# The gated layer's banks for the filling bodies, and the last layer inside the loop's last four bodies

## The diff under test

There are two parts. In the filling bodies, the attention's projections of groups 0 to 2 go to `a_ps` and the wide products of the edge layer of groups 0 to 4 to `gate_ps`; the filling bodies get an order of their own on DVE, POOL, ACT and PE (`fill`), and body 0 begins on PE with a wait for both. The last layer's block is gone. Its groups are worked at places of the bodies 14 to 17: counting nine places per body from body 14, the sums of group c stand at `LAST_PLACES[c]`, the norm's statistics three places ahead, the rows two places ahead, and the output one place behind. So seven groups have their sums in bodies 14 and 15, eight in body 16 and one in body 17. The last layer uses `side_ps` and buffers that other layers have finished with; the low part of its rows is written by POOL and no longer by DVE.

```diff
+LAST_PLACES = [3, 5, 7, 10, 12, 14, 16] + list(range(18, 26)) + [31]
 
...
     def from_group(self, first):
         return self.within(first, GROUPS)
+
+
+class Last:
+
+    def __init__(self, body, place):
+        def at(p):
+            return [At(0, c) for c in range(GROUPS) if LAST_PLACES[c] == p]
+        p = (body - LAST_BODY) * 9 + place
+        self.stats, self.rows, self.sums, self.out = at(p + 3), at(p + 2), at(p), at(p - 1)
 
 
...
-        front_ps = side_ps[:, 2:4, :]
         edge_ps = side_ps[:, 0, :].rearrange("p (b n) -> p b n", b=GROUP)
-        wide_ps = side_ps[:, 2:4, :].rearrange("p c t -> p (c t)").rearrange("p (b f) -> p b f", b=GROUP)
+
+        def front_of(at):
+            return a_ps if at.ahead_of(3) else side_ps[:, 2:4, :]
+
+        def wide_of(at):
+            banks = gate_ps if at.ahead_of(5) else side_ps[:, 2:4, :]
+            return banks[:].rearrange("p c t -> p (c t)").rearrange("p (b f) -> p b f", b=GROUP)
 
...
+            def last(now, place):
+                if now.last[place]:
+                    for at in now.last[place].out:
+                        sp.wait_ge(conv_x_ready, (at.index + 1) * 2)
+                        sp.dma_start(dram["out"].rearrange("b n d -> n b d")[:, group(at.index), :],
+                                     k.x[:, group(at.index), :]).then_inc(stored, 16)
 
...
+            def last(now, place):
+                if not now.last[place]:
+                    return
+                for at in now.last[place].stats:
+                    dve.wait_ge(x_done, (at.index + 1) * CHUNKS)
+                    if at.index > 0:
+                        dve.wait_ge(conv.moments_ready, at.index * GROUP)
+                    for b in range(GROUP):
+                        stats(conv, at, b)
+                    moments(conv, at)
+                for at in now.last[place].out:
+                    dve.wait_ge(conv_biased, at.index + 1)
+                    for i in range(2):
+                        dve.wait_ge(conv_y_ready, at.index * 2 + i + 1)
+                        xh = k.x[:, bass.ds(at.index * GROUP + 2 * i, 2), :]
+                        dve.tensor_tensor(xh, xh, last_ps[:, 2 * i:2 * i + 2, :], ALU.add).then_inc(conv_x_ready, 1)
+                for at in now.last[place].sums:
+                    for c in range(CHUNKS):
+                        dve.wait_ge(conv_a_hi, at.index * CHUNKS + c + 1)
+                        dve.tensor_tensor(conv_aT[at.parity][:, LO, c, :], sum_ps[:, c, :], conv_aT[at.parity][:, HI, c, :],
+                                          ALU.subtract).then_inc(conv_a_lo, 1)
+
...
+            def last(now, place):
+                if not now.last[place]:
+                    return
+                for at in now.last[place].stats:
+                    rstd(conv, at)
+                for at in now.last[place].rows:
+                    pool.wait_ge(conv.rows_hi, at.index + 1)
+                    pool.tensor_tensor(conv_rows[at.parity][:, LO], conv_full[:], conv_rows[at.parity][:, HI],
+                                       ALU.subtract).then_inc(conv.rows_lo, 1)
+                    xg = k.x[:, group(at.index), :]
+                    pool.tensor_tensor(xg, xg, k.conv_bias[:].broadcast_to([P, GROUP, FEATURES]), ALU.add).then_inc(conv_biased, 1)
+
...
+            def last(now, place):
+                if not now.last[place]:
+                    return
+                for at in now.last[place].sums:
+                    if at.index == 0:
+                        act.wait_ge(v_ready, GROUPS * 2)
+                        act.wait_ge(scores_ready, GRAPHS)
+                    if at.index > 1:
+                        act.wait_ge(conv_y_ready, (at.index - 1) * 2)
+                    for c in range(CHUNKS):
+                        act.wait_ge(conv_a_ready, at.index * CHUNKS + c + 1)
+                        act.copy(conv_aT[at.parity][:, HI, c, :], sum_ps[:, c, :]).then_inc(conv_a_hi, 1)
+                for at in now.last[place].rows:
+                    act.wait_ge(conv.rstd_step, (at.index + 1) * 4)
+                    if at.index == 0:
+                        act.wait_ge(gat_done, GROUPS)
+                        act.wait_ge(mixed_in, GROUPS * 2)
+                        act.wait_ge(att_hT_in, GROUPS * HT_DMAS)
+                    act.wait_ge(conv.rows_lo, at.index)
+                    for b in range(GROUP):
+                        act.activation(conv_full[:, b, :], k.x[:, at.index * GROUP + b, :], ACT.Relu,
+                                       scale=conv.rstd[:, b:b + 1], bias=conv.neg_mean[:, b:b + 1]).then_inc(conv.full_ready, 1)
+                    act.wait_ge(conv.full_ready, (at.index + 1) * GROUP)
+                    if at.index > 1:
+                        act.wait_ge(conv_a_ready, (at.index - 1) * CHUNKS)
+                    act.copy(conv_rows[at.parity][:, HI], conv_full[:]).then_inc(conv.rows_hi, 1)
+
...
-                    pe.wait_ge(v_lo, (x.at.index + 1) * CHUNKS)
+                    if not now.filling:
+                        pe.wait_ge(v_lo, (x.at.index + 1) * CHUNKS)
                 if now.mid and i == 0:
                     pe.wait_ge(edge_ready, now.mid.index + 1)
-                if now.mid and i == 1:
+                if now.mid and i == 1 and not now.filling:
                     pe.wait_ge(wh_lo, (now.mid.index + 1) * 2)
-                if i > 1 and now.front:
+                if i > 1 and now.front and not now.filling:
                     pe.wait_ge((q_lo, k_lo)[i - 2], (now.front.index + 1) * CHUNKS)
                 if x.after(3):
                     pe.wait_ge(mixed_ready, x.at.index * GROUP + (i - 2))
@@ -1394,30 +1651,58 @@
...
+            def fill(now, i):
+                f = now.front
+                if now.mid and i == 0:
+                    transformed(now.mid)
+                if f and i == 1:
+                    pe.wait_ge(att_hT_in, (f.index + 1) * HT_DMAS)
+                    if f.from_group(1):
+                        pe.wait_ge(v_lo, f.index * CHUNKS)
+                    project(f, "q", q_ready)
+                if f and i == 2:
+                    pe.wait_ge(q_lo, (f.index + 1) * CHUNKS)
+                    project(f, "k", k_ready)
+                if now.mid and i == 3:
+                    mix_edges(now.mid)
+                mix_and_close(now, i)
+                if now.fresh and i == 4:
+                    if now.mixing(3):
+                        pe.wait_ge(mixed_ready, now.mixing(3).n + 1)
+                    edges(now.fresh)
+                if f and i == 4:
+                    pe.wait_ge(k_lo, (f.index + 1) * CHUNKS)
+                    project_v(f)
...
+            def last(now, place):
+                for at in now.last[place].out:
+                    pe.wait_ge(conv_a_lo, (at.index + 1) * CHUNKS)
+                    pe.wait_ge(conv_x_ready, at.index * 2)
+                    if now.late:
+                        i = (place - 1) // 2
+                        pe.wait_ge(mixed_ready, now.mixing(min(i, 1)).n + 1)
+                        pe.wait_ge(x_ready, now.closing(i).n + 1)
+                    for b in range(GROUP):
+                        last = product(pe, last_ps[:, b, :], lambda a, c: conv_aT[at.parity][:, a, c, nodes(b)],
+                                       lambda m, c: k.w[:, m, SPLIT["conv"] + c, :])
+                        if b % 2:
+                            last.then_inc(conv_y_ready, 1)
+                for at in now.last[place].sums:
+                    pe.wait_ge(conv.rows_lo, at.index + 1)
+                    pe.wait_ge(conv_a_lo, at.index * CHUNKS)
+                    pe.wait_ge(masked, GRAPHS * 2)
+                    for c in range(CHUNKS):
+                        for b in range(GROUP):
+                            last = product(pe, sum_ps[:, c, nodes(b)], lambda a, i: conv_rows[at.parity][:, a, b, half(c)],
+                                           lambda m, i: k.adjT[:, m, :], chunks=1)
+                        last.then_inc(conv_a_ready, 1)
+
             def body(now):
+                if now.opening:
+                    pe.wait_ge(y_ready, 5 * GROUP)
+                    pe.wait_ge(v_lo, 3 * CHUNKS)
...
+                        if now.last[p]:
+                            last(now, p)
...
-        for layer in (graph_layers, conv_layer):
-            layer(nc, sem, dram, k)
+        graph_layers(nc, sem, dram, k)
```

More of the change, by code:

```diff
@@ L475, in __init__ @@
                 self.mid = one(g.shift(5))
+                self.opening = isinstance(g.index, int) and g.index == 0
+                tail = isinstance(g.index, int) and g.index >= LAST_BODY
+                self.last = [Last(g.index, place) if tail else None for place in range(9)]
                 self.filling = isinstance(g.index, int) and g.index < 0
@@ L784, in renorm, with fill @@
                     stats(gru, now.late, b)
-            def body(now):
-                step, before = now.steps[0], now.before[0]
-                if now.fresh and now.filling:
```

(73 more changed lines are left out.)

326 lines of the change are left out of this document (157 added, 169 removed).

## What the kernel has to compute

```python
h = relu(layernorm(x)); x = x + gat(h, W, a, beta, adj)      # edge softmax, one head
h = relu(layernorm(x)); x = x + attention(h, adj, q k v o)   # 8 heads, masked by adj
h = relu(layernorm(x)); x = x + gated(h, adj, w3 u3 w4 w5 u5)  # 3 steps of a gated unit:
#   a = adj @ h; z, r = sigmoid(a W + h U + b); hv = tanh(a W5 + (r * h) U5 + b); h = (1 - z) h + z hv
h = relu(layernorm(x)); x = x + (adj @ h) @ weight + bias    # the last layer
```

## Baseline

| what | value |
|---|---|
| median of 3 runs | 1413.4 us |
| the profiled execution, its own time | 1417.67 us |
| its span in the trace | 1415.8 us |
| PE busy | 1166.2 us, 82% |
| DVE, ACT, POOL busy | 65%, 66%, 62% |
| granted TensorE clock, mean | 0.947 |
| first matmul of the gated layer | at 243.3 us |
| first operation of the last layer on the chain of waits | at 1306.89 us |
| last entry of the chain of waits (x_res) | at 1411.61 us |

### One profiled run, no edit

One profiled execution on the slowest core, in us unless ns is written; L12 is line 12 of the kernel. 1 busy time (PEld: TensorE's weight loads), 2 busy tenths in 40 slices (PEclk: granted clock), 3 DMA queues, 4 the chain that ended last, 5 costly groups with the idle time before them and its releaser, 6 DMA issues. The chain is left out here.

```text
span 1415.8 us, 29786 instructions
## 1 busy us (share of the span) xinstructions
PE 1166.2 (82%) x10214; PEld 687.6 (49%) x10214; DVE 927.2 (65%) x2743; ACT 938.4 (66%) x1931; POOL 875.5 (62%) x843
## 2 busy tenths in 40 slices
PE   0335555699999999989999999999999999985576
PEld 0223334364655555555555555555555545442465
DVE  6354557566858575858596868777676655432897
ACT  1364666677777778777878777786777765442664
POOL 3242344657777767776777777767576675442685
PEclk9977768899999999999999999999999999996799
DMA  4222363435353646364637373444444343100123
GB/s 139 67 58 54 77 114 68 90 68 106 68 105 69 108 67 108 65 111 64 112 62 123 63 118 69 94 75 81 78 80 72 53 89 60 35 16 15 38 96 104
DMA packets 372609, 111.14 MB, mean 79 GB/s; under 512 B 352112, under 2 KB 372336, under 8 KB 372464
## 3 DMA queue, kind: packets, MB, share of 16 engines
q1 hardware_dynamic: 372464, 109.29, 40.9%
HBM read 12.79 MB, written 8.39 MB: 15 GB/s over the span
## 5 line engine op out<-in xcount | busy, mean ns | idle before, releaser
L61 PE MATMUL mid_gate_ps<-mid_aT,w_split 128*128 128x512 f16 x1152 | 259.4, 379 | 6.7 <-ACT mid_r L1077 6.7
L926 POOL TENSOR_TENSOR mid_prob<-mid_score,mid_prob 128x512 f16<-128x512 f32 x128 | 167.6, 1329 | 20.5 <-ACT mid_prob L1117 20.5
L61 PEld LDWEIGHTS mid_gate_ps<-mid_aT,w_split 128*128 128x128 f16 x1152 | 109.2, 98 | 143.0 <-ACT mid_r L1077 14.8
L887 POOL TENSOR_TENSOR mid_rh<-mid_r,mid_rh 128x512 f16<-128x512 f32 x96 | 109.7, 1164 | 99.9 <-ACT mid_rh L1083 99.9
L876 POOL TENSOR_TENSOR mid_new<-mid_new,mid_h 128x512 f32<-128x512 f32 x96 | 121.4, 1283 | 68.8 <-ACT mid_new L1062 68.6
L1108 ACT ACTIVATE mid_score<-mid_score,mid_row_min 128x128 f32<-128x128 f32 x512 | 160.6, 393 | 4.1 <-DVE mid_row_min L740 4.1
L740 DVE CUSTOM_DVE_ANT_0 mid_score<-mid_side_ps,mask_bias 128x128 f32<-128x128 f32 x512 | 113.9, 284 | 41.8 <-issue 20.5
L61 PE MATMUL mid_a_ps<-mid_aT,w_split 128*128 128x512 f16 x576 | 132.4, 379 | 3.8 <-DVE x_res L729 3.8
L61 PE MATMUL mid_gate_ps<-mid_hT,w_split 128*128 128x512 f16 x576 | 134.5, 384 | 0.0
L61 PE MATMUL mid_a_ps<-mid_rh,w_split 128*128 128x512 f16 x576 | 132.3, 379 | 1.0 <-POOL mid_rh L887 0.8
L881 POOL TENSOR_TENSOR mid_hT<-mid_h,mid_hT 128x512 f16<-128x512 f32 x64 | 72.7, 1158 | 90.8 <-ACT mid_hT L1072 90.8
(11 more groups left out here) (145 smaller groups left out, 2611.4 us busy)
## 6 DMA issues: line engine op xcount, KB each, us to landing
x_res<-in_x SPq DMA_DIRECT2D x16, 512.0 KB, 4.4
out<-x_res SPq DMA_DIRECT2D x16, 512.0 KB, 2.9
raw_weights<-in_weights SPq DMA_DIRECT2D x1, 3328.0 KB, 15.8
mid_probT<-mid_prob SPq DMA_TRANSPOSE x64, 4.5
mid_mixedT<-mid_mixed_split SPq DMA_TRANSPOSE x64, 2.8
rows<-in_rows SPq DMA_DIRECT2D x1, 512.0 KB, 4.0
mid_rows<-mid_hT SPq DMA_TRANSPOSE x32, 4.9
raw_weights<-in_weights SPq DMA_DIRECT2D x1, 256.0 KB, 2.8
```

The costliest lines, as they stand in the source:

```text
L61: last = pe.matmul(out, stationary(a, c), moving(b, c), start=start and c == 0 and n == 0, stop=stop and c == chunks - 1 and n == len(PART ...
L887: pool.tensor_tensor(rh[:, LO, c, :], r[:, c, :], rh[:, HI, c, :], ALU.subtract).then_inc(rh_lo, 1)
L926: pool.tensor_tensor(prob[x.parity][:, LO, heads(h), :], score[x.parity][:, heads(h), :], prob[x.parity][:, HI, heads(h), :], ALU.subtract ...
```

## Forecast, written ahead of the run

The kernel was taken as bound at both ends by chains of dependent work and in between by TensorE; 1413.4 - 25 (behind) - 25 (in front) = 1363 us, range 1335 to 1392 us.

## On the chip

Faster: a run takes 1.3% less time than it did.

The changed kernel takes 1397.2 us, the median of 4 runs (1391.8 to 1397.7), against 1413.9 us for the kernel before, now the median of 4: a ratio of 0.9871 over all runs (0.988 by the two medians), with a 95% interval from 0.9846 to 0.9897. It is faster by about 17 us. The forecast was 50 us.

The account below looks back on a forecast made before the run.

Parts of the forecast that it names:

- the front: Filling bodies: separate banks and the new order remove TensorE waits, about 8 us in each of three full bodies, 25 us gained.
- the end: Last layer's block, moved into bodies 14 to 17: costs 29 + 35 + 20 = 84 us in place of 109, 25 us gained.
- bodies 14 and 15 are bound by TensorE, so that seven groups add 29 us: Bodies 14 and 15: TensorE busy for 28.84 of 30 us, so their seven groups add about 29 us.
- the way in which the kernel would end slower: Bodies 14 to 16: last layer's in-order operations hold up gated steps by more than the block cost; 1425 us, chance 0.05.
- body 16 adds 35 us: Body 16: eight groups go in, TensorE's part 36 us, GpSimd's 57 us in the steps' chain; 35 us added.
- the last group's chain takes 20: Behind body 16: group 15 needs its norm, sums, output and store alone, about 20 us.
- GpSimd's price of about 7 us a group: Body 16: bias 2.36 us, low rows estimated at as much, norm estimated at 2.5 us; 57 us for eight groups.

## Afterwards

### Why the prediction was right on the front and wrong on the end

**The measured outcome has one main cause.** The kernel went from 1413.9 to 1397.2 us, where 1363 was forecast. The change gained 21 to 27 us in the filling bodies and lost 7 at the end (262.1 in place of 255.2 us from body 14 on), because in bodies 14 and 15 seven groups of the last layer cost 58.7 us (154.4 against 95.7) for 27.7 us of matmuls: their operations stood ahead of the gated steps' own in the queues of ScalarE and GpSimd. With the same operations put behind the steps' in these two bodies the cost fell to 39.2 us (134.9 against 95.7), the whole end from 262.1 to 244.8 us, and the kernel took 1381.1 us in place of 1397.2.

**That the front gains 25 us, all on the path: right.** A filling body was to lose TensorE's wait of 9.5 us for the value's low part and some waits at the shared banks, 8 us for each of three bodies and a little before them. By the starts of the value's projection, the gain was 5.9 us up to the first, then 8.1 and 5.8 us a body, and 4.5 more up to the first gated step: 24.3 us, and 27 us by body 14. TensorE's waits for the value's low part fell from 24.6 us in three to 3.9 in two, and one of 14.2 us at the shared bank went, while those for the query's low part grew from 4.7 to 13.7 us. Whether the banks or the new order brought more was not separated. With this part alone, and the last layer's old block behind, the kernel took 1392.1 us, 21 us less than before.

**That bodies 14 and 15 are bound by TensorE, so that seven groups add 29 us: this step failed.** The row it was read from, 28.84 of 30 us busy up to 1270 us, holds the end of body 15 and the start of body 16, but TensorE was indeed busy for 93.0 of 95.7 us in bodies 14 and 15. Its own price was close (seven times the forecast's own 4.45 us a group is 31, not 29): the sums of a group take 1.34 us of its time and the outputs 2.62 us, by the starts of the rows, 7 x 3.96 = 27.7 us. But TensorE was 97% busy there because the other engines answered in time, and it did not stay so when they had more to do ahead of their answers. The 58.7 us are 27.7 us of matmuls, 21.2 us more idle time (23.9 against 2.7) and 9.9 us more busy time of the same matmuls, at a granted clock of 0.91 and 0.92 in place of 1.00. The forecast named this mechanism only as the way in which the kernel would end slower, at 1425 us with 5 in 100, and put it at nothing in the sum for these two bodies.

How a wait arises: ScalarE ended the candidate's tanh at 1149.5 us, and GpSimd, with rows (2.13 us), bias (2.35 us) and a norm of the last layer ahead of it in its queue, began the step's change at 1155.0. VectorE, ScalarE and, with 6.6 us idle, TensorE followed. At 1177.5 us the next candidate was ready, and ScalarE first waited for and copied the last layer's sums and wrote its rows, so that the tanh began at 1183.0, 5.6 us later. The Trainium skill ("PSUM — Partial Sum Buffer", section "Engine vs sequencer instructions") says that "ScalarE/VectorE/GpSimdE queues are strict FIFO"; the trace agrees, with a change that was ready and began 5.5 us later behind work that nothing urgent waited for.

Three rivals do not explain it. If TensorE's amount of work set the time, running one in three of the seven groups' matmuls would have shortened the two bodies by the 18.7 us that TensorE lost; they got 9.9 us shorter. If GpSimd's amount did, moving the rows' low part to VectorE would have brought the 13 us that GpSimd lost in the two bodies; it brought 7.5, with 6.8 us more for VectorE. Both loads count, but the order alone brought 19.5 us in the two bodies and 17.3 over the whole end, from which no work is taken. The third is that VectorE got slower beside a busier GpSimd: the three operations that it does in each step (`mid_new`, `mid_h`, `mid_r`) took 31.3 us in the two bodies before, 40.1 in the changed kernel and 41.8 in the reordered one. So this slowing is there and may be a part of the cost that remains, but it is not what the new order took away. A first, partial reordering that left the last layer's rows ahead of r on ScalarE brought 11.2 us in these bodies, lost 4.6 in body 16, and gave 1392.9 us.

**That body 16 adds 35 us and the last group's chain takes 20: right.** Counting on from the old block's start, the end was to cost 29 + 35 + 20 = 84 us in place of 109. It cost 262.1 - 146.3 = 115.8 us, where 146.3 us is the stretch from body 14 to the block's start before. Without the 58.7 us of bodies 14 and 15 that leaves 57.0 us, with 55 forecast. Cut at the start of the last group's norm (1373.35 us; before, 1306.89), body 16 and what follows up to there takes 85.4 in place of 50.6 us, 34.8 more, and the last group's chain 22.2 us. GpSimd's price of about 7 us a group was somewhat high: 2.44 us for the bias, some 2.2 for the rows and 1.8 for the norm, 6.4 in all. The 35 us were set by judgement and not worked out from it, so that they were met is in part luck. In body 16 TensorE has a wait of 12.1 us for VectorE's low part of the sums; the chain through it runs over GpSimd's rows, bias and change too. Its order was not tried.

**What remains open.** With the reordering, seven groups still cost 39.2 us: 27.7 of matmuls, 8.2 of idle time, 3.4 more busy time of the same matmuls at the lower clock. (This leaves out what moved into body 16, which took 2.7 us more.) Of the 31 us that the seven groups cost above their matmuls' price the order brought back 19.5; why the other 11.6 remain was not shown. Whether a full reordering, with body 16 as well, would reach the matmuls' price was not run. With no sums in bodies 14 and 15 at all the kernel took 1382.4 us, as good as the reordered one: the seven groups then cost 35 us behind body 15, and the first norms and rows 7 us in it. So it was not shown that any of the last layer is better placed in these two bodies than behind them.

### What to carry to other kernels

When filler work goes into a stage whose busiest engine has no slack, price it on every engine's queue and not on the busiest engine alone: for each place, ask which operation of the chain stands next in that queue, and how long it has been ready when its turn comes. Put filler behind the hand-overs of the chain (here tanh, change, casts of h and r), also when that engine is idle for much of the time (GpSimd was busy for 108 of 154 us here). And where a change has two parts, keep the first as its own kernel: here it was worth all of the gain.

### What the runs showed of the hardware

VectorE and GpSimd slowed each other beyond the added work. In body 14 of the changed kernel, VectorE's product of r and h, two halves, ran beside the last layer's rows and bias on GpSimd; the first VectorE row is the same pair of halves, earlier, beside small operations only:

```profile
1140.70 1.28 DVE L769 SCALAR_TENSOR_TENSOR mid_r<-mid_r,mid_h 128x512 f32<-128x512 f32 x2
...
1164.98 4.54 DVE L769 SCALAR_TENSOR_TENSOR mid_r<-mid_r,mid_h 128x512 f32<-128x512 f32 x2 [1.13 <-ACT mid_r L1253]
```

```profile
1166.18 2.79 POOL L1081 TENSOR_TENSOR x_res<-x_res,conv_bias 128x1024 f32<-128x1024 f32 x1
```

The bias takes 2.35 us at 1151.0. So filler on GpSimd can delay a step through VectorE too, whatever its order. The Trainium skill ("SBUF — State Buffer", section "Who interferes with whom") says that a VectorE instruction with two inputs in SBUF contends with a GpSimd instruction that reads SBUF; this row agrees, with 4.54 against 1.28 us. How much of the time this is was not measured by itself. It goes the other way too: in body 15 of the kernel that took 1381.1 us, GpSimd's low part of the rows, 2.13 us elsewhere in that trace, took 5.05 us from 1204.7 us on, while VectorE did a step's three operations one behind the other, in 1.26, 1.29 and 1.29 us.

TensorE paid for idle time twice. In body 14 of the changed kernel, twelve matmuls that take 2.75 us at a granted clock of 1.00 took 4.73 us right behind the wait of 6.56 us, at a granted clock of 0.57 (from 1164.9 to 1169.6 us), most of it at the lower level of 1.2 GHz. Over bodies 14 and 15, at a granted clock of 0.91 and 0.92 in place of 1.00, the same matmuls took 9.9 us more.
